# Second attention with key blocks in pairs: 18 instead of 20 block visits a head, softmax offsets worked out in two halves

### What does this kernel compute?

```python
x = x + _layernorm(_L0_attn_ref(_layernorm(x), ...))
x = x + _layernorm(_L0_ffn_ref(_layernorm(x), ...))
x = x + _layernorm(_L1_attn_ref(_layernorm(x), ...))   # the stage of the change
x = x + _layernorm(_L1_ffn_ref(_layernorm(x), ...))

def _L1_attn_ref(query, w_q, b_q, w_k, b_k, w_v, b_v, w_o, b_o):
    q = (query @ w_q + b_q).reshape(B_, T_, NUM_HEADS, HEAD_SIZE)
    k = (query @ w_k + b_k).reshape(B_, T_, NUM_HEADS, HEAD_SIZE)
    v = (query @ w_v + b_v).reshape(B_, T_, NUM_HEADS, HEAD_SIZE)
    logits = jnp.einsum('bthd,bThd->bhtT', q, k) * jax.lax.rsqrt(jnp.float32(HEAD_SIZE))
    mask = (i >= j).astype(logits.dtype)
    logits = logits - 10000000000.0 * (1.0 - mask)
    weights = jax.nn.softmax(logits, axis=-1)
    attn = jnp.einsum('bhtT,bThd->bthd', weights, v).reshape(B_, T_, NUM_HEADS * HEAD_SIZE)
    return attn @ w_o + b_o
```

### What was edited?

A head's key blocks go in pairs. The long query block has five fixed pairs, the short one has one, and three pairs are flexible: each takes queries, keys and rows of the one or the other by numbers of the core. That makes 9 pairs, 18 visits; the last of the five banks holds one pair and the four two-column products of the keys' bias, which were a step (R) of their own. ACT's exponentials are cut in five, not three. POOL picks the queries three times a head. The offsets are worked out in two steps, M and N, on either side of the split of the last transposed bank. ACT scales the first flexible result (F) ahead of its copy of the last transposed bank; DVE adds the second and the short one in FF, the long one and the third in G. The flexible keys and rows are picked pair by pair, between the steps of the first head, not all before it. Masks and the numbers of each core are remade to suit.

```diff
-                                dve.tensor_scalar(sh.mask_own[:, s, :], key, row[:, s:s + 1], MASKED, ALU.is_gt,
+                            masks = sh.mask_own[:].rearrange("p s t -> p (s t)")
+                            for s in range(5):
+                                dve.tensor_scalar(masks[:, s * 2 * P:(s + 1) * 2 * P], key[:, 0:2 * P], row[:, s:s + 1], MASKED, ALU.is_gt,
                                                   ALU.mult)
...
-    QUADS = 5
-    LONG = 3
+
+    BANKS = 5
+    FLEX = 3
+    PAIR = 2 * P
+    PARTS = (
+        (("long", 0, 2 * PAIR),),
+        (("long", 4, 2 * PAIR),),
+        (("long", 8, PAIR), (0, 10, PAIR)),
+        ((1, 12, PAIR), ("short", 0, PAIR)),
+        ((2, 14, PAIR),),
+    )
+    CUTS = (("long", 0, 5), (0, 5, 6), (1, 6, 7), ("short", 7, 8), (2, 8, 9))
+    EXPS = (1, 1, 2, 4, 5)
 
     def __init__(self):
-        S, T, PV, E = ([[(kind, u, j) for j in range(self.QUADS)] for u in range(HEADS)] for kind in ("S", "T", "PV", "E"))
+        S, T, PV, E = ([[(kind, u, j) for j in range(self.BANKS)] for u in range(HEADS)] for kind in ("S", "T", "PV", "E"))
         near = lambda u: 0 <= u < HEADS
         piece = lambda t, u, j: [t[u][j]] if near(u) else []
         one = lambda kind, u: [(kind, u)] if near(u) else []
         steps = one("Q", 0) + one("QP", 0)
         for i in range(HEADS + 2):
             new, old, done = i, i - 1, i - 2
-            steps += piece(S, new, 0) + piece(E, old, 0) + piece(S, new, 1) + one("R", new) + piece(E, old, 1)
-            steps += one("OT", done) + one("RD", new) + piece(E, old, 2) + piece(T, old, 0) + one("I", old)
+            steps += piece(S, new, 0) + piece(E, old, 0) + piece(S, new, 1) + piece(E, old, 1) + piece(E, old, 2)
+            steps += one("OT", done) + piece(E, old, 3) + piece(E, old, 4) + piece(T, old, 0) + one("I", old)
             steps += one("Q", new + 1) + one("AV", done) + piece(S, new, 2) + piece(T, old, 1) + piece(PV, old, 0)
             steps += one("QP", new + 1) + one("W", done) + piece(S, new, 3) + piece(T, old, 2) + piece(PV, old, 1)
-            steps += piece(S, new, 4) + one("N", new)
-            for j in range(3, self.QUADS):
-                steps += piece(T, old, j) + piece(PV, old, j - 1)
-            steps += piece(PV, old, self.QUADS - 1) + one("G", old)
+            steps += piece(S, new, 4) + piece(T, old, 3) + one("M", new) + piece(PV, old, 2) + one("F", old)
+            steps += piece(T, old, 4) + one("N", new) + piece(PV, old, 3) + one("FF", old) + piece(PV, old, 4)
+            steps += one("G", old)
...
+                        for f in range(FLEX):
+                            e = FLEX * u + f
+                            if e:
+                                pool.wait_ge(s_sel, e)
+                            for s in range(OWN):
+                                pool.tensor_scalar(halves[:, s], qp[:, u % 2, :, :, s * P:(s + 1) * P].bitcast(F32),
+                                                   keep[:, s, f:f + 1], 1.0, ALU.mult, ALU.mult).then_inc(s_halves, 1)
+                            pool.wait_ge(s_halves, 2 * (e + 1))
+                            if u >= 2:
+                                pool.wait_ge(s_scores, BANKS * (u - 2) + f + 3)
...
-                        for s in range(OWN):
...
-                            m = pe.matmul(dots[:, 2 * s:2 * s + 2], qL[:, h, qs], bkS[:, u, 2:4], start=False, stop=True)
-                        m.then_inc(s_dots, 1)
...
+                        at = 0
+                        for what, first, width in plan.PARTS[j]:
+                            if what in range(FLEX):
+                                pe.wait_ge(s_sel, FLEX * u + what + 1)
+                                pe.wait_ge(s_keys, 2 * what + 2)
+                                x = lambda n, c: qf[:, h, what, n, c, :]
+                            else:
+                                mine = slice(0, P) if what == "short" else slice(P, 2 * P)
+                                x = lambda n, c: qp[:, h, n, c, mine]
+                            xs = slice(first * P, first * P + width)
+                            m = product(S[:, e % 2, at:at + width], [p for c in range(C) for p in split_passes(
+                                x(0, c), x(1, c), sh.xH[:, c, xs], sh.xL[:, c, xs])])
+                            at += width
+                        if j == BANKS - 1:
+                            if u == 0:
+                                pe.wait_ge(s_set, 1)
+                            for s in range(OWN):
+                                qs, to = slice(s * P, (s + 1) * P), at + 2 * s
+                                pe.matmul(S[:, e % 2, to:to + 2], qH[:, h, qs], bkS[:, u, 0:2], start=True, stop=False)
+                                m = pe.matmul(S[:, e % 2, to:to + 2], qL[:, h, qs], bkS[:, u, 2:4], start=False,
+                                              stop=True)
+                        m.then_inc(s_scores, 1)
...
-                        pe.wait_ge(s_exp, 3 * u + (1 if j < LONG else j - LONG + 2))
-                        for k in range(QUAD):
+                        pe.wait_ge(s_exp, BANKS * u + plan.EXPS[j])
+                        for k in range(len(plan.blocks(j))):
...
-                        if u == 0:
-                            pe.wait_ge(s_rl["pool" if j % 4 < 2 else "dve"], j % 2 + 1)
+                        if u == 0 and j < 4:
+                            pe.wait_ge(s_rl["pool" if j < 2 else "dve"], j % 2 + 1)
                         elif j == 0:
                             pe.wait_ge(s_mean, u)
-                        if j == LONG + 1 and u + 1 < HEADS:
-                            pe.wait_ge(s_r, u + 2)
-                        out = region[1] if j < LONG else region["flex"] if j == LONG else region[0]
-                        for k in range(QUAD):
-                            b, ks = j % 4 * QUAD + k, slice(k * P, (k + 1) * P)
+                        if j == BANKS - 1:
+                            pe.wait_ge(s_lent, u + 1)
+                        blocks = plan.blocks(j)
+                        for k, (what, b) in enumerate(blocks):
+                            ks = slice(k * P, (k + 1) * P)
+                            first = (k == 0 or blocks[k - 1][0] != what) and not (what == "long" and j)
+                            last = (k == len(blocks) - 1 or blocks[k + 1][0] != what) and not (what == "long" and j < 2)
                             for i, (x, y) in enumerate(split_passes(ptH[:, n, ks], ptL[:, n, ks],
                                                                     rowsH[:, b, :], rowsL[:, b, :])):
-                                m = pe.matmul(out, x, y, start=(j in (0, LONG, LONG + 1) and k == 0 and i == 0),
-                                              stop=(j >= LONG - 1 and k == QUAD - 1 and i == 2))
...
-                    elif kind == "E" and step[2] < 3:
+                    elif kind == "E":
                         j = step[2]
                         if j == 0:
                             act.wait_ge(s_neg, u + 1)
-                        cut = scores[u % 2][:, (0, LONG, LONG + 1)[j] * TQ:(LONG, LONG + 1, LONG + 2)[j] * TQ]
-                        of = (1, 2, 0)[j]
+                        what, a, b = plan.CUTS[j]
+                        cut, of = scores[u % 2][:, a * PAIR:b * PAIR], slot_of[what]
+                        total = sums[:, u % 2, what:what + 1] if of >= OWN else totals[:, u % 2, of, 0:1]
                         act.activation(cut, cut, ACT.Exp, scale=scale, bias=nb[:, u % 2, of:of + 1],
-                                       accum_out=sums[:, u % 2, of:of + 1]).then_inc(s_exp, 1)
+                                       accum_out=total).then_inc(s_exp, 1)
+                    elif step == ("N", 0):
+                        for j in (2, 3):
+                            act.wait_ge(s_rows, 1 if j == 2 else FLEX)
+                            act.copy(quad(rowsH, j), quad(sh.N, j)).then_inc(s_copied, 1)
...
+                    elif kind == "F":
+                        act.wait_ge(s_pv, BANKS * u + 3)
                         act.wait_ge(s_inv, u + 1)
                         if u:
                             act.wait_ge(s_mean, u)
                         for s in range(OWN):
-                            a = act.activation(lent[:, s, :], region["flex"], ACT.Identity, scale=wi[:, s:s + 1])
+                            a = act.activation(lent[:, s, :], region[0], ACT.Identity, scale=wi[:, 0, s:s + 1])
                         a.then_inc(s_lent, 1)
...
+                def choose(f, signal, tiles):
+
+                    nonlocal parts
+                    for n, (out, here, there) in enumerate(tiles):
+                        shape = here.shape[1]
+                        half = part[:, n * TQ:(n + 1) * TQ].rearrange("p (a b) -> p a b", a=shape)
...
+                    dve.wait_ge(s_part, parts)
+                    for n, (out, here, there) in enumerate(tiles):
```

(146 more changed lines are left out.)

74 lines of the change are left out of this document (29 added, 45 removed).

### Where does the old version spend its time?

One profiled execution on the slowest core, in us unless ns is written; L12 is line 12 of the kernel. 1 busy time (PEld: TensorE's weight loads), 2 busy tenths in 40 slices (PEclk: granted clock), 3 DMA queues, 4 the chain that ended last, 5 costly groups with the idle time before them and its releaser, 6 DMA issues. The chain is left out here.

```text
span 1269.2 us, 20976 instructions; the slowest of 8 cores (1259.5 to 1269.2 us)
## 1 busy us (share of the span) xinstructions
PE 1092.6 (86%) x7520; PEld 790.2 (62%) x7528; DVE 770.6 (61%) x1740; ACT 645.8 (51%) x1030; POOL 249.9 (20%) x368
## 2 busy tenths in 40 slices
PE   3936989999999999997699997499999999995797
PEld 2823444444444444444588887488888888885797
DVE  4345787778787878862346544555555555543597
ACT  4502565556666676665436543344535453533565
POOL 2010112121212212212213312513122312210200
PEclk9955898799999999998799999699999999996799
DMA  3890013041231403002000000200011001001890
GB/s 105 226 130 6 2 30 48 10 60 31 39 52 19 60 18 51 2 2 69 3 1 1 1 1 1 76 17 20 16 34 34 29 6 34 18 1 37 246 270 10
DMA packets 30321, 57.50 MB, mean 45 GB/s; under 512 B 4811, under 2 KB 20621, under 8 KB 27789
## 3 DMA queue, kind: packets, MB, share of 16 engines
q1 hardware_dynamic: 30221, 56.16, 19.4%
HBM read 47.17 MB, written 8.72 MB: 44 GB/s over the span
## 5 line engine op out<-in xcount | busy, mean ns | idle before, releaser
L701 DVE TENSOR_REDUCE x_own<-n_M 128x1 f32<-128x512 f32 (+3 forms) x640 | 347.9, 602 | 60.3 <-PE n_M L590 54.4
L590 PE MATMUL n_M<-keys,queries 48*128 48x512 f32 (+2 forms) x640 | 244.1, 460 | 56.4 <-DVE x_own L701 26.9
L615 PE MATMUL n_S<-queries,keys 50*128 50x512 f32 (+2 forms) x640 | 233.5, 448 | 11.3 <-DMA queries<-oL 9.1
L590 PEld LDWEIGHTS n_M<-keys,queries 48*128 48x128 f32 x640 | 116.2, 198 | 198.7 <-DVE x_own L701 143.6
L671 ACT ACTIVATE N<-n_S 128x1024 f32<-128x1024 f32 (+3 forms) x160 | 141.1, 897 | 77.8 <-PE n_S L615 76.0
L671 ACT ACTIVATE X<-n_S 128x1024 f32<-128x1024 f32 (+3 forms) x160 | 140.4, 900 | 71.5 <-PE n_S L615 69.7
L615 PEld LDWEIGHTS n_S<-queries,keys 50*128 50x128 f32 x640 | 107.0, 190 | 24.2 <-DMA queries<-oL 9.9
L1475 ACT CAST w_ptH<-w_TR 128x512 fp32r<-128x512 f32 x80 | 46.8, 585 | 105.9 <-PE w_TR L1382 105.9
L1399 PE MATMUL w_O<-w_rowsH,w_ptH 128*128 128x256 f32 x320 | 96.1, 300 | 3.6 <-DVE w_ptL L1582 2.9
L1329 PE MATMUL w_S<-xH,w_reach 128*128 128x512 f32 x256 | 89.7, 402 | 1.4 <-DVE w_reach L1534 1.4
L1399 PE MATMUL w_O<-w_rowsH,w_ptL 128*128 128x256 f32 x320 | 90.3, 282 | 0.0
(11 more groups left out here) (278 smaller groups left out, 2506.8 us busy)
## 6 DMA issues: line engine op xcount, KB each, us to landing
split_qk<-f_stage SPq DMA_DIRECT2D x32, 256.0 KB, 4.1
e_wS<-in_expert_weights SPq DMA_DIRECT2D x4, 1920.0 KB, 22.4
keys<-split_qk SPq DMA_DIRECT2D x48, 128.0 KB, 6.7
queries<-split_qk SPq DMA_DIRECT2D x48, 128.0 KB, 8.0
X<-in_L_attn_x SPq DMA_DIRECT2D x8, 512.0 KB, 8.4
e_wS<-in_expert_weights SPq DMA_DIRECT2D x2, 1536.0 KB, 12.9
e_gate<-gates SPq DMA_DIRECT2D x4, 704.0 KB, 19.9
queries<-oL SPq DMA_DIRECT2D x128, 2.0 KB
```

What stands on the lines that cost most here:

```text
L590: m = pe.matmul(out[:, 0:max(width, 2 * P)], ops.side(queries, h)[:, p % 2, i * P:(i + 1) * P], ops.side(keys, h)[:, p % 2, c * TQ:c * TQ ...
L615: m = pe.matmul(S[:, n % 2, h, at:TQ], ops.side(keys, h, 2)[:, p % 2, j * P:(j + 1) * P], ops.side(queries, h, 2)[:, p % 2, qi * TQ + at:( ...
L701: dve.tensor_reduce(pieces[:, k % 2, h, i % BQ, c:c + 1], src[:, 0:width], AX.X, ALU.max)\
```

### How long did it take before?

| what | value |
|---|---|
| times of three runs | 1275.25, 1289.63, 1375.04 us |
| the profiled execution: its own time | 1270.94 us |
| its span on the slowest core (all cores 1259.5 to 1269.2) | 1269.2 us |
| PE, DVE, ACT, POOL busy, share of the span | 86%, 61%, 51%, 20% |
| second attention, first query product to last | about 797 to 1160 us |
| the sums of the keys' bias (w_rdot), one a head, first and last of 16 | 819.3 and 1125.4 us |
| ACT copy of a transposed bank (L1475) / scaling of half of the flexible result (L1482), mean | 585 / 471 ns |
| DVE low part of a transposed bank (L1582) / adding half of a result (L1590), mean | 692 / 479 ns |
| DVE picking the flexible keys and rows before the first head (L1512, L1514) | 799.4 to 805.6 us |

### Faster or slower?

Slower: a run takes 0.87% more time than it did.

The changed kernel took 1288.03 us (median of 20 runs) against 1277.32 us for the kernel before, measured beside it in as many; the ratio is 1.0087, 95% interval 1.0057 to 1.0118, or about 11 us more. (The times given are medians of all runs, while every ratio leaves out the runs in which the cores of a die were granted a lower clock and took some per cent longer; 1289.63 us was the median of only three runs.) The profiled execution of the changed kernel has a span of 1281.9 us on its slowest core, 1269.5 to 1281.9 us over the cores.

The account below looks back on a forecast made before the run. TensorE was taken to bound the second attention. 26 us less PE work, 13 more waiting and 3 back at the start made 16 us less than the profiled 1270.94, 1255; forecast 1256 us, 8 times in 10 between 1236 and 1282.

Parts of the forecast that it names:

- TensorE bounds the stage, and work taken from it counts unless waits eat it: Second attention: PE is busy 97.26 of 100 us, so work removed from PE saves time unless new waits arise.
- 1.6 us less PE work a head: Each head: half a bank less of scores, transposes and row products, 0.70 + 0.18 + 0.74 us; 26 us over 16 heads.
- A new wait because ACT scales the first flexible result ahead of its copy of the last transposed bank: Each head after the third PV: PE waits about 0.9 us more; the old split wait, 0.46 us, mostly goes.
- The chain: ACT's scalings, bank copy, split, then last PV: about 2.5 us, with 1.6 us of PE work to fill it.
- The turned result comes later because of five additions in a row and five exponentials: End of each head: PE's wait for the turned result's low part, 0.65 us, grows by about 0.4.
- About 3 us back at the start: Stage start: picking one pair of keys and rows first gives back about 4 us, later picking takes one or two.
- The forecast gain: Stage start: about 4 us back from PE's 7.4 us wait for the first low queries.
- what the later picking cost: Stage start: picking the other keys and rows later takes back one or two of the 4 us gained.
- The strongest way to slower: DVE's longer row of additions delays next score banks and transposed output: waits grow 3 us a head, about 1290 us.

Follow-up runs that it names:

- the four variants of it: Changed kernel with POOL idle during N (ratio to before 0.9876), one pick a head (0.9894), early query weights (1.0028), or idle POOL and early weights together (0.9857).
- The two kernels with an idle POOL: Changed kernel with POOL's third pick and three low halves of weights held until N is done, 1263.61 us; the same plus early query weights, 1262.15 us.

### Why was the prediction wrong?

The forecast was 16 us faster, 1256 us, with a range of 1236 to 1282 us; the kernel became 11 us slower, 1288.03 against 1277.32 us.

**Main cause.** POOL now picks queries three times a head, about 8 us of work where it had 2.7, and this work lies over the moment at which DVE works out the softmax offsets. DVE's small operations with two operands in SBUF then last until the running POOL instruction ends: 0.82 and 1.22 us where 0.15 and 0.17 are the price with POOL idle. So DVE's last additions end late, and PE waits about 1.3 us a head for the result that it is to transpose. That wait and 0.2 us more waiting for the split of a transposed bank consumed the 1.45 us a head that the fewer key blocks save: a head took 21.0 us before and 21.2 after. With the same work on POOL, but none of it during the offsets, a head took 19.76 us, which is the 21.0 less 1.45 and plus the 0.2, and the kernel 1263.61 us, ratio to before 0.9876. So the heads gained next to nothing (0.5 us in all), and the loss that was measured lies at the stage's start, up to the first head's result: 62.8 us where it was 56.5. Of this, 5.2 us are POOL's queue as well: the picks stand ahead of query weights that PE waits for.

The Trainium skill, page "SBUF — State Buffer", section "Who interferes with whom", says that a DVE instruction with two inputs in SBUF contends with a GpSimd instruction that reads SBUF, and that the order of issue, not the shape, decides which of the two blocks. The traces agree: in the changed kernel such an operation of DVE, begun behind POOL's, ended within 0.03 us of it (1007.23 and 1007.22, 1008.50 and 1008.47), while reductions (0.16 us) and additions with one operand in PSUM (0.48 us) kept their time.

Point by point:

- **TensorE bounds the stage, and work taken from it counts unless waits eat it: right.** PE's busy share of a steady 100 us fell from 97.26 to 89.51 us with no gain in time, and rose to 95.89 us when the wait was taken away.
- **1.6 us less PE work a head: nearly right, mis-sized.** It is 1.45 us, since each of the two banks made of two pairs takes 1.44 us and not 1.39, and the products of the half bank that is left take 0.82 us and not 0.74.
- **A new wait because ACT scales the first flexible result ahead of its copy of the last transposed bank, 0.9 us a head, while an old wait of 0.46 us mostly goes: right in kind, mis-sized.** PE's weight loads waited for splits for 0.52 us a head in the steady part before and for 0.73 us after (5.2 and 7.3 us in ten waits), 0.2 us more and not 0.4. The chain was called about 2.5 us, but its parts, two scalings of 0.47, a copy of 0.59 and a split of 0.69, add up to 2.2, which makes a new wait of 0.6 us.
- **The turned result comes later because of five additions in a row and five exponentials, and PE's wait for its low part grows by 0.4 us a head: the step that failed.** That wait did not grow (10.5 and 10.4 us over all heads). PE's new wait stood one step earlier, at the transposes of the result, and was about 1.3 us (12.8 us in ten heads). The additions were not its cause: with all five in place it was gone from the steady heads once POOL was idle during the offsets. The forecast had no term for POOL's extra picks, and of POOL it said only that it had about half of its time free. The trace of the kernel before could have warned: there one small operation of the offsets took 0.60 us in every second head, ending with a POOL instruction, and 0.22 us in the others.
- **About 3 us back at the start: wrong in sign.** The forecast gain was there: PE's waits for the low part of the first heads' queries went from 10.5 to 3.9 us, the first of them from 7.1 to 2.3. But the picks of the first two heads also stand in POOL's queue ahead of the low halves of the third head's query weights, for which PE waited 5.3 us. (In that queue one pair of POOL's scalings took 3.37 us, where 1.36 is usual, while DVE ran a subtraction of rows with both operands in SBUF for 2.74 us; that DVE held POOL there fits, but no run tests it.) With these weights alone made before the second head's picks, the start took 57.6 us and not 62.8 (56.5 before), and the kernel 1284.76 us, ratio 1.0028. So the start is longer than before even without that wait. PE also waited 2.6 us for score banks that DVE's maxima set free late, where DVE now picks rows between them, and 1.5 us longer for the first exponentials; no run tells these apart, so what the later picking cost, one or two microseconds in the forecast, stays open.
- **The strongest way to slower: the right place, not the right cause.** It named DVE's longer row of additions, holding back the next scores and the transposed output, and 3 us a head more waiting. The output was held back, but by the small operations ahead of that row, and the waits grew by about 1.5 us a head.

What stays open: the stage explains 6.7 us of the 11 (the interval of the ratio, 0.57% to 1.18%, is 7 to 15 us). In the profiles the stage also begins later, as a mean over the cores: at 788.6 us before, at 793.8 in the changed kernel, and at 792.8 to 796.2 in the four variants of it. There is one profile of each, and within the execution of the kernel before the cores differ there by 8.3 us (783.5 to 791.8). The two kernels with an idle POOL gained against before about what their stage did (15.3 us of stage for a ratio of 0.9876, 17.5 for 0.9857). So a cost of the change ahead of the stage is not shown, and a small one is not excluded.

### What carries over to other kernels?

Work given to an engine with time to spare can still have a price where its instructions overlap with another engine's small ones on the critical path. Before moving work to POOL, look at what DVE does at that moment: here each tiny operation with two operands in SBUF paid up to almost a whole POOL instruction, and holding POOL until the chain was done gave 1.4 us a head back. And look at what stands behind the new work in the same queue: here PE waited for it in the first heads.

### What did the runs show of the hardware?

An operation of DVE on two columns cost 1.20 us, eight times its 0.15, against a single POOL instruction that began 0.10 us ahead of it. The cost went by what was left of POOL's instruction (the operations that it caught in the lines above took 0.55 to 1.22 us) and not by whether DVE's had two columns (0.82 and 1.20 us) or six (1.22). POOL's 512-column instructions took 1.28 to 1.30 us in the heads with two operands and 0.69 with one, and in the changed kernel two such operations of DVE, one behind the other, together lost 1.7 us a head.
